# Graph attention and convolution: the factors' order, the spread of work over the score units, and the spread of the norm steps in the last chunk

## What was changed

The first stage makes seven factors in another order, over four pairs of PSUM banks in place of three, with five of them split ahead of unit 0, one more ahead of unit 2 and one more ahead of unit 4. Five factors come between units 25 and 41. The projections of the values move to units 3, 9, 15 and 20, and the bounds' steps are set elsewhere. Ten matmuls on zeros come first on TensorE, and one small Identity activation on ScalarE. Two loads of the adjacency matrix are issued ahead of the convolution weights. In the second stage, the items at which VectorE sums a chunk's nodes and squares, and the steps at which GpSimd centers and takes the variance, lie 8 items (4 steps) apart, where the nodes' and squares' steps of four chunks lay 4 items (2 steps) apart.

```diff
@@ -66,11 +66,11 @@
 
 MOVED = (1, 3, 4, 5, 7)
 
-VALUES_AT = (0, 3, 0, 3)
+VALUES_AT = (3, 9, 15, 20)
 VALUE_TILES = T // len(VALUES_AT)
 
-BOUNDS_AT = (6, 14)
-BOUND_STEPS_AT = (1, 8, 15)
+BOUNDS_AT = (6, 12)
+BOUND_STEPS_AT = (4, 7, 13)
 DRAIN = STEPS + 16
 
 CHUNK_GROUPS = 2 * CHUNK_STEPS // GROUP_ITEMS
@@ -138,10 +138,10 @@
 
 
 
-SUMS_AT = (462, 466, 470, 474, 540)
-SQUARE_SUMS_AT = (486, 490, 494, 498, 556)
-CENTERS_AT = (229, 231, 233, 235, 271)
-VARIANCES_AT = (245, 247, 249, 251, 283)
+SUMS_AT = (458, 466, 474, 482, 546)
+SQUARE_SUMS_AT = (470, 478, 486, 494, 558)
+CENTERS_AT = (229, 233, 237, 241, 273)
+VARIANCES_AT = (237, 241, 245, 249, 281)
 
 
 def result_in(g):
@@ -156,13 +156,18 @@
 
 
 SELF, OTHER = 0, 1
-FACTORS = ((SELF, 0), (SELF, 3), (OTHER, 0), (OTHER, 3), (OTHER, 1), (OTHER, 4), (OTHER, 2), (OTHER, 5),
-           (SELF, 1), (SELF, 2), (SELF, 4), (SELF, 5))
-FACTORS_FIRST = 8
-LATE_AT = (18, 22, 26, 30)
-
-FULL_AT = tuple(2 * (e // 2 * 2) + 3 + e % 2 for e in range(FACTORS_FIRST)) + tuple(
-    2 * e + 2 for e in range(FACTORS_FIRST, len(FACTORS)))
+FACTORS = ((SELF, 0), (OTHER, 3), (OTHER, 0), (OTHER, 4), (OTHER, 1), (OTHER, 5), (OTHER, 2),
+           (SELF, 1), (SELF, 3), (SELF, 2), (SELF, 4), (SELF, 5))
+FACTORS_FIRST = 7
+
+FACTOR_BANKS = (1, 2, 0, 3, 1, 2, 3, 3, 3, 3, 3, 3)
+
+UNIT_NEEDS = {0: 5, 2: 6, 4: 7, UNITS: 12}
+LATE_AT = (25, 29, 33, 37, 41)
+
+FULL_AT = tuple(4 * (e // 2) + 3 + e % 2 for e in range(FACTORS_FIRST // 2 * 2)) + tuple(
+    2 * e + 2 for e in range(FACTORS_FIRST // 2 * 2, len(FACTORS)))
+WARM = 10
 TURN_FIRST = UNITS + 2
 
 
@@ -386,9 +391,7 @@
 
         def factor_bank(e):
 
-            if e < FACTORS_FIRST:
-                return pW[:, 2 * (e % 3):2 * (e % 3) + 2, :]
-            return pW[:, MISC:OUT + 1, :]
+            return pW[:, 2 * FACTOR_BANKS[e]:2 * FACTOR_BANKS[e] + 2, :]
 
         def factor_place(e):
 
@@ -396,11 +399,7 @@
             return (FS, FO)[side][:, :, C * c:C * c + C]
 
         def values_bank(v):
-            return (pO, pO, misc, misc)[v]
-
-        def values_count(v):
-
-            return sorted(range(len(VALUES_AT)), key=lambda g: VALUES_AT[g]).index(v) + 1
+            return pO
 
         def rows_of(h):
 
@@ -470,6 +469,8 @@
             for h in range(2):
                 sp.dma_start(wv[F * h:F * h + F, :].rearrange("f (h d) -> f h d", h=H),
                              kernel.rearrange("h f d -> f h d")).then_inc(v_in, 16)
+            for p in range(2, A_RING):
+                load_rows(p)
             for h in range(2):
                 for g in range(2):
                     sp.dma_start(WA[F * h:F * h + F, :, F * g:F * g + F], wt).then_inc(wa_in, 16)
@@ -478,8 +479,7 @@
             apart(sp)
             for h in range(2):
                 sp.dma_start(WD[F * h:F * h + F, :, F * h:F * h + F], wt).then_inc(wd_in, 16)
-            for p in range(2, 5):
-                load_rows(p)
+            load_rows(A_RING)
             sp.dma_start(biasb[:, :], bias.rearrange("a b h d -> (a b h d)").partition_broadcast(P)
                          ).then_inc(bias_in, 16)
             for n in range(AHEAD):
@@ -519,16 +519,28 @@
                 mm(factor_bank(e)[:, p, 0:C], wqk[rows, PAIRS * side + p, :], xTv[rows, C * j:C * j + C],
                    start=True, stop=True).then_inc(proj_full, 1)
 
+            def warm():
+
+
+                pe.wait_ge(consts, 1)
+                zero = OT[:, :].bitcast(BF16)
+                for i in range(WARM):
+                    mm(misc[:, :], zero[:, 0:128], zero[:, 0:512], start=True, stop=True)
+
             def factors_first(i):
 
-                pe.wait_ge(xv_in[FACTORS[2 * i][1] % NJ], 16)
-                if i >= 1:
-                    pe.wait_ge(split_done, max(2 * i - 2, 1))
+                for e in (2 * i, 2 * i + 1):
+                    if e < FACTORS_FIRST:
+                        pe.wait_ge(xv_in[FACTORS[e][1] % NJ], 16)
+                        before = [b for b in range(e) if FACTOR_BANKS[b] == FACTOR_BANKS[e]]
+                        if before:
+                            pe.wait_ge(split_done, before[-1] + 1)
+                        elif FACTOR_BANKS[e] == 3:
+                            pe.wait_ge(consts, N_CONST)
                 for p in range(PAIRS):
                     for e in (2 * i, 2 * i + 1):
-                        if p == 0 and e % 2 == 1 and e >= 3:
-                            pe.wait_ge(split_done, e - 2)
-                        factor(e, p)
+                        if e < FACTORS_FIRST:
+                            factor(e, p)
 
             def factor_late(e):
 
@@ -543,11 +555,11 @@
             def project_values(v):
 
                 pe.wait_ge(v_in, 32)
-                if VALUES_AT[v] == 0:
-
-                    pe.wait_ge(consts, N_CONST)
+                if v == 0:
+
+                    pe.wait_ge(split_done, FACTORS_FIRST)
                 else:
-                    pe.wait_ge(val_done, 2)
+                    pe.wait_ge(val_done, v)
                 for t in range(VALUE_TILES):
                     half, tile = divmod(VALUE_TILES * v + t, HALF)
                     rows = slice(F * half, F * half + F)
@@ -571,10 +583,8 @@
             def scores_a(n):
 
                 t, j, h = n // TILE_UNITS, n // H % NJ, n % H
-                if n == 0:
-                    pe.wait_ge(split_done, FACTORS_FIRST)
-                if n == UNITS:
-                    pe.wait_ge(split_done, len(FACTORS))
+                if n in UNIT_NEEDS:
+                    pe.wait_ge(split_done, UNIT_NEEDS[n])
                 if n >= 3:
                     pe.wait_ge(max_done, n - 2)
                 for a in range(2):
@@ -835,18 +845,18 @@
                         last.then_inc(acc_full, 1)
                 turn_back(GROUPS - 1)
 
+            warm()
             pe.wait_ge(w_in, 16)
-            for i in range(FACTORS_FIRST // 2):
+            for i in range(FACTORS_FIRST // 2 + 1):
                 factors_first(i)
             for n in range(AHEAD):
+                scores_a(n)
                 for g in range(len(VALUES_AT)):
                     if VALUES_AT[g] == n:
                         project_values(g)
-                scores_a(n)
                 if n in LATE_AT:
                     factor_late(FACTORS_FIRST + LATE_AT.index(n))
                 if n == BOUNDS_AT[0]:
-                    pe.wait_ge(val_done, len(VALUES_AT))
                     bound(0, bounded[:, 0:1], bounded[:, :], BOUND_FIRST)
                 if n == BOUNDS_AT[1]:
                     bound(1, bounded[:, 0:1], bounded[:, :], BOUND_SECOND)
@@ -863,6 +873,7 @@
         @block.vector
         def _(dve):
             v = nc.vector
+            v.memset(OT[:, :], 0.0).then_inc(consts, 1)
             v.memset(part[:, :], 0.0).then_inc(part_set, 1)
             dve.wait_ge(part_set, 1)
             for i in range(2):
@@ -876,7 +887,6 @@
             v.memset(WD[:, :, :], 0.0).then_inc(consts, 1)
             v.memset(bounded[:, :], LN_BOUND / 2).then_inc(consts, 1)
             v.memset(VA[:, :, :, :], 1.0).then_inc(consts, 1)
-            v.memset(OT[:, :], 0.0).then_inc(consts, 1)
             v.memset(pO[:, :], 0.0).then_inc(consts, 1)
             v.memset(hmax[:, :], 0.0).then_inc(consts, 1)
             v.memset(cm[:, :, :, 0], LEAST).then_inc(least_set, 1)
@@ -1191,16 +1201,18 @@
                         for s in range(SLOTS):
                             between(l, j, s)
 
-            for e in range(FACTORS_FIRST):
+            for e in range(FACTORS_FIRST - 1):
                 split_factor(e)
             for at in range(AHEAD):
                 maximum_a(at)
+                if at == 0:
+                    split_factor(FACTORS_FIRST - 1)
                 if at < AHEAD - 1:
                     after_unit(at)
                 if at == TURN_FIRST + 3:
                     place_shift(0)
-                if at in LATE_AT:
-                    split_factor(FACTORS_FIRST + LATE_AT.index(at))
+                if at - 2 in LATE_AT:
+                    split_factor(FACTORS_FIRST + LATE_AT.index(at - 2))
                 if at == BOUND_STEPS_AT[0]:
                     absolute_weights()
                 if at == BOUND_STEPS_AT[1]:
@@ -1248,7 +1260,7 @@
 
             def place_values(v):
 
-                act.wait_ge(val_full, values_count(v))
+                act.wait_ge(val_full, v + 1)
                 cp(VA[:, VALUE_TILES * v:VALUE_TILES * v + VALUE_TILES, :, 0:D],
                    values_bank(v)[0:P, 0:VALUE_TILES * F].rearrange("p (t h d) -> p t h d", t=VALUE_TILES, h=H)
                    ).then_inc(val_done, 1)
@@ -1388,6 +1400,8 @@
                                              bias=bcol[:, l:l + 1], scale=unscale[:, l:l + 1]).then_inc(ht_done, 1)
 
             act.wait_ge(part_set, 9)
+
+            nc.scalar.activation(std[0:1, 0:1], part[0:1, 3:4], ACT.Identity)
             for e in range(FACTORS_FIRST):
                 take_high(e)
```

## The program it belongs to

```python
# layer 0, per graph: x is 3000 x 64, adj is 3000 x 3000 of 0 and 1, 4 heads of 16
feats   = einsum('nf,hfo->hno', x, kernel)
f_self  = einsum('nf,hfd->hnd', x, attention_kernel)
f_other = einsum('nf,hfd->hdn', x, attention_kernel_2)
masked  = leaky_relu(adj * (f_self @ f_other), 0.2) / sqrt(16)
attn    = softmax(masked + where(adj == 0, -1e9, 0), -1) * adj
x = layernorm(x + relu(attn @ feats + bias))
# layer 1: three graph convolutions
for l in range(3):
    H = adj @ (H @ Wm[l].T) + H @ Ws[l].T + b[l]        # H = x at first; relu after l = 0 and 1
x = layernorm(x + H)
```

## Where the time went without the edit

| | us |
|---|---|
| median of 3 runs (lowest, highest) | 759.2 (756.95, 759.52) |
| profiled execution, its own time | 756.88 |
| its span, slowest core | 755.0 |
| TensorE busy | 692.6 (92%) |
| VectorE busy | 601.8 (80%) |
| ScalarE busy | 470.9 (62%) |
| GpSimd busy | 253.4 (34%) |

### One profiled run, no edit

How to read it: one execution, slowest core, us unless ns; L and a number is a source line. 1 busy time by engine, 2 the same in 40 slices (tenths; PEclk the granted TensorE clock), 3 DMA queues, 4 the chain that set the end, 5 groups by cost and what they waited for, 6 DMA issues and landing times.

```text
span 755.0 us, 13002 instructions; the slowest of 8 cores (750.9 to 755.0 us)
## 1 busy us (share of the span) xinstructions
PE 692.6 (92%) x4594; PEld 284.7 (38%) x4594; DVE 601.8 (80%) x1479; ACT 470.9 (62%) x923; POOL 253.4 (34%) x274
## 2 busy tenths in 40 slices
PE   4877799999999999999999999999888999999994
PEld 1532223434333333334333433334222335555542
DVE  3797998999999999999999999999978983120024
ACT  3301005999899999899898998899667871101100
POOL 1112233354343643464434734354246500000000
PEclk8655555999999999999999999999989999999997
DMA  8353354456465546455275555423115000000001
GB/s 176 100 148 91 105 135 134 132 135 178 122 167 135 146 122 160 131 138 159 83 187 136 138 155 133 134 58 84 48 27 161 27 0 2 1 1 1 2 14 27
DMA packets 32570, 76.08 MB, mean 101 GB/s; under 512 B 13994, under 2 KB 14378, under 8 KB 32506
## 3 DMA queue, kind: packets, MB, share of 16 engines
q1 hardware_dynamic: 32506, 75.27, 37.6%
HBM read 74.45 MB, written 0.77 MB: 100 GB/s over the span
## 4 chain that ended last, share of the span: by engine, by line
PE 79%; DVE 10%; ACT 5%; issue 3%; DMA 1%; POOL 0%; SPq 0%; DVEq 0%; POOLq 0%
PE pW L679 18%; PE pW L668 13%; PE pW L829 12%; PE pW L636 12%; PE pW L643 10%; DVE pW L930 5%; PE pW L590 4%; PE pW L519 3%; DVE pW L978 3%; ACT E L1283 2%; PE pW L760 1%; PE pW L581 1%; PE pW L833 1%; ACT pW L1275 1%; ACT FS L1245 1%
## 5 line engine op out<-in xcount | busy, mean ns | idle before, releaser
L1283 ACT ACTIVATE E<-pW 125x500 f32<-125x500 f32 x576 | 301.6, 594 | 31.4 <-PE pW L668 29.2
L941 DVE CUSTOM_DVE_ANT_0 pW<-pW,M 125x500 f32<-125x500 f32 x456 | 299.7, 698 | 12.4 <-PE pW L590 11.4
L636 PE MATMUL pW<-FS,FO 49*125 49x500 f16 x576 | 207.3, 415 | 4.0 <-DVE SH L968 2.2
L978 DVE SCALAR_TENSOR_TENSOR pW<-pW,MT 125x500 f32<-125x500 f32 x291 | 196.5, 702 | 10.3 <-PE pW L636 6.1
L668 PE MATMUL pW<-FQ,FO 49*125 49x500 f16 x576 | 186.6, 404 | 10.7 <-DVE pW L978 4.7
L1275 ACT ACTIVATE pW<-pW 125x500 f32<-125x500 f32 x285 | 161.5, 586 | 44.9 <-PE pW L636 42.4
L590 PE MATMUL pW<-FO,FS 49*125 49x500 f16 x456 | 173.8, 401 | 2.1 <-ACT ON L1268 2.0
L1436 POOL TENSOR_SCALAR M<-A 125x1000 bf16<-125x1000 f32 x72 | 73.7, 1024 | 289.2 <-PE pW L643 163.6
L643 PE MATMUL pW<-MT,ident 64*125 64x500 bf16 (+1 forms) x570 | 156.5, 380 | 0.0
L679 PE MATMUL pW<-E,VA 125*17 125x500 f32 x1152 | 151.5, 598 | 2.0 <-ACT OT L1322 1.8
L636 PEld LDWEIGHTS pW<-FS,FO 49*125 49x125 f16 x576 | 72.6, 133 | 142.3 <-issue 75.6
(11 more groups left out here) (112 smaller groups left out, 298.3 us busy)
## 6 DMA issues: line engine op xcount, KB each, us to landing
A<-in_adj SPq DMA_DIRECT2D x72, 437.5 KB
AT<-in_adj_turned SPq DMA_DIRECT2D x72, 437.5 KB
A<-in_adj SPq DMA_DIRECT2D x72, 50.8 KB
AT<-in_adj_turned SPq DMA_DIRECT2D x72, 50.8 KB
E<-in_x_turned SPq DMA_DIRECT2D x3, 250.0 KB, 5.1
X<-in_x SPq DMA_DIRECT2D x2, 375.0 KB
out<-H SPq DMA_DIRECT2D x6, 125.0 KB
WA<-in_layer_weights SPq DMA_DIRECT2D x4, 96.0 KB, 5.7
```

The costliest lines, as they stand in the source:

```text
L636: mm(bank_b(u)[0:P, 0:C], FO[rows_of(h), h // 2, P * i:P * i + P], FS[rows_of(h), h // 2, C * k:C * k + C], start=True, stop=True).then_in ...
L941: v.tensor_tensor_reduce(pu, pu, M16[:, p % M_RING, C * a:C * a + C], 1.0, NEG, ALU.add, ALU.max, cm[:, p // NJ % 2, h, 1 + at:2 + at]).th ...
L978: v.scalar_tensor_tensor(out=pu, in0=pu, scalar=0.0, op0=ALU.max, in1=MT[:, e % RING, i % 2, :], op1=ALU.add).then_inc(relu_done, 1)
L1283: nc.scalar.activation(place_e(u), bank_b(u)[0:P, 0:C], ACT.Exp, scale=0.2 / SCORE_SCALE ** 2).then_inc(exp_done, 1)
```

## A guess before measuring

VectorE bounds the first stage's units, after a ring of PE, ScalarE and VectorE; the tail waits on masks. First stage 12 - 2.4 + 3, about 12.5 us, plus 6 in the tail: 18.5 off 759.2, giving 740.7 us, range 734 to 749.

## Timing with the edit

Faster: a run takes 1.6% less time than it did.

The changed kernel takes 747.04 us (median; 745.82 to 747.59) against 758.33 us (756.95 to 759.52) for the kernel before in the same comparison: a ratio of 0.9844, 95% interval 0.9822 to 0.9865. That is 11.3 us off. The forecast was 740.7 us, from 759.2. In one of the four executions with each late factor's split one unit sooner (756.75 us), the cores of one die had a lower granted clock, and it is left out of that run's time.

What follows compares the result with a forecast made beforehand.

Steps and rivals of the forecast that it cites:

- 12 us for an earlier first maximum: First stage, before the units: six splits end and the first maximum starts at about 17 us, not 29.18, 12 us earlier.
- 6 us for the tail: Tail, 540 to 570 us: one chunk per group lets masks go between, giving 6 us back of VectorE's 7.85 idle.
- fewer waits on bank pairs: First stage's start: with four bank pairs, factors 2 and 3 need no split before them; part of the 12 us.
- fewer splits ahead of unit 0: First stage's start: six splits precede maximum 0, and two move behind its start; part of the 12 us.
- the table load going ahead: First stage's start: ScalarE's table load goes ahead of the first copy; part of the 12 us, no size of its own.
- spreading them and splitting two units later should give back 3 of them in all: First stage's units: VectorE idles where PE makes late factors and values in one lump; 3 us of this come back.
- the 2.4 us for the two splits that moved in: First stage: splits of factor 6 and the fifth late one move behind the first maximum's start, costing 2.4 us.
- The way to slower: Second stage: center_nodes delays masks 3 us, four times, and the first stage keeps only 6 us; 765 us, chance 0.01.
- The half clock of the first stage: First stage: TensorE's half clock of 60 to 70 us was expected to stay.

## Looking back

### Why the prediction was right on the direction and the range, and where its terms missed

The forecast was 740.7 us (734 to 749), faster. It is 747.04: inside the range and in its slow half. Of the 18.5 us expected, 11.3 came. By the cores' medians, its 12 us for an earlier first maximum were 11.1, its 6 us for the tail were 4.1, and the stretch between the maxima, which was to shrink by 0.6 us, grew by 3.2.

**Main cause: the maxima of the first stage start earlier, and that reaches the end.** The prediction gave 12 us for the start of the first maximum; by the eight cores it was 11.1 us (28.9 to 17.8). VectorE has its 60 maxima to make from there on, and the second stage follows at once. What is left of the 11.1 us at the last maximum, 8.0 us, stands to the end: with the first stage's change alone the kernel took 750.12 us, 8.1 us below the kernel before, the stretch of 410 us behind the maxima and the convolutions took as long as before, and the tail 1.0 us less.

**What made the start earlier** was put down to fewer waits on bank pairs, to fewer splits ahead of unit 0, and to the table load going ahead. Of these, only the table load was taken back by itself. Without the small activation the first maximum comes at 20.1 us, 2.4 us later: about 1.1 us of it is the first copy's later start, and the rest goes with a granted clock that then falls to half among the next factors in all eight cores, not in three. The Trainium skill, "ScalarE: Activation LUTs", section "What ACT_TABLE_LOAD costs", gives about 1283 ns for the load itself; the trace has 1.28 us. The ten matmuls on zeros add nothing: without them the kernel took 747.21 us and the first maximum came at 17.7 us. They speed the first four factors from 5.38 to 3.64 us and hold their start back from 4.78 to 6.25 us, and the two nearly cancel. So some 8.7 us are left for order and banks, and for the clock that came with them, though this remainder was not taken apart: five splits ahead of the first unit's scores and not eight, and four factors made before any split. Before, TensorE stood 3.93 us for a split behind its first two factors, and the slowest core's granted clock was half from 12.2 to 22.4 us; the pair made there took as long as four factors at full clock in the changed kernel (3.64 us):

```profile
19.05 3.60 PE L519 MATMUL pW<-E,wqk 64*128 64x500 f32 x8 [0.84 <-DVE FO L887]
```

**Step that failed: "spreading them and splitting two units later should give back 3 of them in all".** With the 2.4 us for the two splits that moved in, the stretch from first to last maximum should have shrunk by 0.6 us. It grew by 3.2, from 89.5 to 92.7: VectorE's busy time in it by 2.2 us, for the two splits, and its idle time, which was to fall by 3, rose from 8.5 to 9.6. In the changed kernel's windows of 70 to 90 us VectorE is busy 7.46 and 7.02 of 10 us. Splitting later did take VectorE's wait for the copy away (6.7 us in four late factors before, none after). But a late factor must wait until the one before has been split, for they share a bank pair, and the later split now comes after two more maxima. TensorE stood 5.1 us for it, then made the factor in 3.7 us at half clock while VectorE had two units in stock, and VectorE waited 10.0 us for scores. With the split one unit after its factor, and nothing else changed, the stretch fell to 88.0 us, the idle time to 4.7 and the kernel to 740.26 us. So the split's place two units later cost 4.7 us in the stage against one unit later, and turned the gain that the prediction had from it and the spreading into a loss.

**A term that was left out: the single factors.** The change makes six factors singly (the seventh and five late ones) where there were four. Two factors on different halves of the input rows run side by side: at half clock two took 3.60 us in the kernel before, and one alone 3.7 in the changed one. With four of the five late steps made by twos, the same matmuls, the stretch was 87.8 us instead of 92.7 (88.2 in the core whose clock stayed at half). The Trainium skill, "TensorE: Matmul & The Clock Gate", section "The mechanism" in the part on packing, says that matmuls in different row groups overlap in the array; this trace agrees, with 3.60 us for two beside 3.7 for one.

**The tail: right in cause, too large in size, wrong on the clock.** The prediction took 6 us of VectorE's 7.85 us idle and a full clock. The tail shrank by 4.1 us; with the norm steps alone on the kernel before it shrank by 3.1, and the whole by 4.3 (753.98 us). GpSimd's stand of 17.7 us, with masks queued behind it, was real, but VectorE waited only 2 x 1.31 us for those masks (waits of the slowest core before, 535 to 610 us):

```profile
DVE pW L978 <- PE pW L636: 6.1, 6, 1.5
DVE pW L978 <- POOL MT L1446: 2.6, 2, 1.3
```

These waits for masks stand in all eight cores before, and in none after. Of the 7.85 us, 4.2 were waits for TensorE's scores while its clock was half, and the clock still fell in six of eight cores after. Its half-clock time in the tail went from 10.2 us to 3.4 by the median of the cores. From the tail's start to item 505 the old order, here and in the run with the first stage's change alone, took 40.7 to 41.1 us in cores with 3.4 us of half clock and mostly 43.1 (42.1 to 43.3) in those with 10.2; the new one took 37.8, 38.9 and 41.0 us with none, 3.4 and 10.2. So about 2 us are the order's at equal clock, and about 2 are the shorter half clock. That the change causes the shorter half clock is not shown: with either part of the change alone the median was 6.8 us.

**The way to slower** that was named, center_nodes holding each group's mask by 3 us, came in part: the longest stand of the slowest core is 3.3 us, of any core 4.0. It costs nothing that the trace shows: VectorE waits for no mask in the tail of any core. Those masks are for items three groups later.

**The half clock of the first stage was expected to stay, and stayed**, though its end did not follow the stage's end fully. The second stage begins 8.0 us earlier, and the clock rises 6.7 us earlier (124.6 against 131.3 us by the cores' medians), so 1 to 2 us more of the second stage run at half clock; VectorE's first six relus show no loss from it (7.8 of the 8.0 us are kept).

Open: why the clock fell in the tail of some cores and not of others with the same program was not settled; how the 8.7 us share out between the fourth bank pair, the shorter list of splits and the clock was not tried apart, nor were the order of the loads and the new places of the values and the bounds; and a split directly behind its factor's unit, as before, was not tried with the new order.

### What to carry to other kernels

When work for a busy engine is moved to a later place in its order, ask who waits for it through a shared buffer: here the split placed later freed VectorE of a wait and made one of 5.1 us for TensorE, because the next factor needs the banks that the split empties. Count how many units of stock the limiting engine has against the longest lump that its supplier makes between two of them, and keep inputs of different row halves together, as an odd one costs as much as a pair. Of idle time beside a long stand, take as the gain only what the limiting engine itself waits for (2.6 us here, of a stand of 17.7), and look at the clock beside it.

### What the runs showed of the hardware that was not expected

The stretch of full clock through the second stage had one length in twelve of the sixteen cores of the two kernels. In six of the eight cores of the kernel before it rose to full between 130.8 and 131.6 us and fell 413.0 us later, in the other two 423.3 us after a rise at 133.0. In six cores of the changed kernel it fell 413.0 us after a rise at 122.9 to 126.1 us. The stretch between is the same work in both. In these twelve cores the fall comes 0.5 to 1.4 us after the end of a stand of TensorE of 2.2 us, for the turn of the last chunk's shifts, so it moved with the work and not with the time. Two cores of the changed kernel had no fall there, one of them core 0:

```profile
530.00:540.00 10.00, 7.54 (x54) 2.46 (x54) 8.82 (x17) 6.58 (x13) 4.64 (x8) 1.00 0.01 1
540.00:550.00 10.00, 9.42 (x60) 2.87 (x60) 9.46 (x18) 7.81 (x16) 6.72 (x11) 1.00 0.63 158
```

On core 3 nearly the same code at 540 to 550 us had a clock of 0.50, with VectorE busy 7.70 us, not 9.46.

In the first stage the slowest core's TensorE was granted half the clock, 1.2 GHz, in every window from 15 to 120 us, while it was busy 7.0 to 9.2 us of each 10 by the profile. The Trainium skill, "TensorE: Matmul & The Clock Gate", section "What's actually happening", has activity release the throttle; over these 105 us the trace doesn't agree, and the measurement decides: here a stretch with TensorE 7 to 9 tenths busy stayed at 1.2 GHz for its whole length.
